# GpSimd's row of ones set ahead of the first gather, its column of ones set by VectorE, and the contraction weights spread in 13 operations in place of two

## The chip, the cores and the metric

The kernel runs on one core of one Trainium2 chip. The metric is device time in microseconds (us) of one execution; a median over several executions is given. The engines of the core are called PE (TensorE), DVE (VectorE), ACT (ScalarE), POOL (GpSimd) and SP (SyncE), as in the profile.

## The reference, cut to what matters

A recommendation model's tower for a batch of 512 items. 26 embedding tables are looked up (26 rows of 64 values for each item), the rows are projected to 128 values and layer-normalised, contracted over the 26 features with weights `Wsi` to 32 rows, normalised again, and multiplied pairwise with each other and with a dense row; the products go through a linear layer and a small MLP.

```python
e = jnp.stack([tbl_0[ids[:, 0]], ..., tbl_25[ids[:, 25]]], axis=1)        # (512, 26, 64)
x = layer_norm(dense_t @ Wd.T, gd, bd)
y = layer_norm(jnp.einsum('bnd,ed->bne', e, Ws), gs, bs)
y = jnp.einsum('bne,pn->bep', y, Wsi)                                     # 26 features -> 32
y = jnp.swapaxes(layer_norm(y, gsi, bsi), 1, 2)
T = jnp.concatenate([x[:, None, :], y], axis=1)                           # (512, 33, 128)
Z = jnp.einsum('bnd,bmd->bnm', T, T)
out = layer_norm(Z[:, TRIL_I, TRIL_J] @ Wl.T, gl, bl) * mask
h = jnp.maximum(jnp.concatenate([out, r_dense_t], axis=1) @ W_top1 + b_top1, 0.0)
y = jnp.maximum(h @ W_top2 + b_top2, 0.0) @ W_top3
```

## The kernel before

The batch is worked off in 16 units (`u` from 0 to 15), four to each tile of 128 items. The lookups of a tile fill 26 blocks of 128 rows in the buffer `emb`; each block is fetched by one indirect transfer issued by POOL (line 321), 104 in all. The first unit of a tile has 8 of them and the other three have 6 each, so units 0 to 14 end with the 98th gather. Semaphore `gathered[u]` counts them.

Each unit passes these stages. PE transposes its blocks (line 339), ACT copies the result (line 644), PE multiplies by the quadratic form (line 348), DVE multiplies and sums (lines 838 and 842), ACT takes the root (line 649), and DVE scales the blocks of `emb` in place (line 850, a `tensor_tensor` whose two inputs both lie in SBUF). PE then contracts the features (line 368) with the weight tile `sel`, ACT copies (line 655), PE expands (lines 382 and 390), DVE and ACT normalise (lines 858 and 868), PE forms the products of pairs (line 407) and rearranges them (line 422), and the linear layers follow (lines 435 to 489). The order of work on each engine is written out by hand in a loop over `i` from -2 to 16; the transposes of unit `i + 2`, the contraction of unit `i + 1` and the products of unit `i - 1` stand in one pass. Unit u's transposes are therefore in the pass `i = u - 2`.

Two set-up parts bear on the change. POOL, ahead of its gathers, sets three tiles: `zx` to zero (line 311), `mx` to zero (line 313), and the column `PR + 1` of every row of `tt` to one (line 315; 512 elements in each partition, 34 elements apart). It then waits for the row numbers `idx`, which DVE makes at line 916. After the eighth gather it sets one row of `zx` to one (line 325), and goes on with the gathers. `tt`'s ones are first read by PE in `x_sums` and `gram`, the row of `zx` by `flat_linear`, and `mx` is filled by DVE in `z_weights`.

DVE makes `sel` from the centred weights `wsel` and a mask, 13 chunks of 6 x 32 elements in each partition, both inputs in SBUF (line 939). Chunks 0 to 3 (768 elements), which the contraction of unit 0 needs, are made in one operation after `g_blocks`; chunks 4 to 12 (1728 elements), which the contraction of unit 1 needs, in one operation in the pass `i = -2`, right after the scaling of unit 0's blocks. `z_weights` and its eight small operations follow it.

In the pass `i = 2` ACT has four `scale_merged` operations on the weights `mw`, which wait for transfers of SP's queue, and which stand ahead of `embt_copy(4)`, on which unit 4's quadratic form waits.

Of the kernel before, what the change touches and what calls it, by code (L numbers as in the profile page):

```python
# [36 lines left out]
PR = 32  # L37
# [10 lines left out]
NCH = HALF * NF // P  # L48
# [4 lines left out]
CHUNKS = [range(0 if m == 0 else (UR * m * NF - 1) // P + 1, (UR * (m + 1) * NF - 1) // P + 1)  # L53
          for m in range(UPT)]
# [35 lines left out]
def build(nc, table, lookups, starts, pack_a, pack_b, bsrep, wdt, denset, wlt, w1, w2, out):  # L90
    with ExitStack() as ctx:  # L91
        def sb(name, shape, dt=F32):
            return ctx.enter_context(nc.sbuf_tensor(name, shape, dt))
# [4 lines left out]
        def sem(name):  # L98
            return ctx.enter_context(nc.semaphore(name))
# [5 lines left out]
        def pa(name, rows=slice(0, P)):  # L105
            lo, hi = COL_A[name]
            return a_sb[rows, lo:hi]

        def pb(name, rows=slice(0, P)):
# [19 lines left out]
        tt = sb("tt", [P, B, YC])  # L129
        zq = [sb(f"zq{i}", [P, ZC, GSL]) for i in range(2)]  # L130
        zx = sb("zx", [P, B])
# [20 lines left out]
        sel = sb("sel", [P, NCH, SW, PR])  # L152
# [42 lines left out]
        ld_rel, ld_first, ld_a, ld_b, ld_x, ld_w1, ld_w2, ld_dt, ld_bs, cleared = (  # L195
            sem(n) for n in ("ld_rel", "ld_first", "ld_a", "ld_b", "ld_x", "ld_w1", "ld_w2", "ld_dt",
                              "ld_bs", "cleared"))
        ld_wl = [sem(f"ld_wl{h}") for h in range(2)]
        ld_wr = sem("ld_wr")
        dense_done, dense_ready, h1_added = sem("dense_done"), sem("dense_ready"), sem("h1_added")  # L200
# [22 lines left out]
        def kof(u):  # L223

            t, m = divmod(u, UPT)
            return (t * NCH + CHUNKS[m][0]) * 2, 2 * len(CHUNKS[m])
# [81 lines left out]
        @block.gpsimd  # L308
        def _(pool):

            pool.memset(zx[:, :], 0.0).then_inc(cleared, 1)
            pool.wait_ge(cleared, 1)
            pool.memset(mx[:, :, :], 0.0).then_inc(cleared, 1)
            pool.wait_ge(cleared, 2)
            pool.memset(tt[:, :, PR + 1], 1.0).then_inc(cleared, 1)
            pool.wait_ge(cleared, 3)
            pool.wait_ge(idx_ready, 1)
            for u in range(NU):
                k0, nk = kof(u)
                for k in range(k0, k0 + nk):  # L320
                    pool.indirect_dma_start(emb[:, k, :], None, table,  # L321
                                            bass.IndirectOffsetOnAxis(ap=idx[:, k:k + 1], axis=0)
                                            ).then_inc(gathered[u], 16)
                if u == 0:
                    pool.memset(zx[96:97, :], 1.0).then_inc(cleared, 1)


        @block.tensor
        def _(pe):
# [13 lines left out]
            def quadratic(u):  # L343

                pe.wait_ge(embt_ready, u + 1)
                _, nk = kof(u)
                for c in range(nk // 2):
                    mm = pe.matmul(pq[:, c * P:(c + 1) * P], embt[u % 2][:, c * P:(c + 1) * P], g2[:, :],  # L348
                                   start=True, stop=True)
                mm.then_inc(q_done, 1)  # L350
# [42 lines left out]
            def gram(u):  # L393
                t, m = divmod(u, UPT)
                pe.wait_ge(t_ready, 2 * u + 2)
                if u == 0:
                    pe.wait_ge(setup_a, AS["xt"])
                    pe.wait_ge(cleared, 3)
                    pe.wait_ge(dense_ready, KH)
                if u:  # L400
                    pe.wait_ge(z_ready, u)
                    pe.wait_ge(zx_ready, u)
                for s in range(2):
                    for j in range(UR):
                        b = t * TILE + s * HALF + UR * m + j
                        q, slot = j % 4, s * 4 + j // 4
                        mm = pe.matmul(pg[32 * q:32 * q + 32, slot * YC:(slot + 1) * YC],  # L407
                                       tt[:, b, 0:PR], tt[:, b, :], start=True, stop=True)
                mm.then_inc(gram_done, 1)
# [16 lines left out]
            def flat_linear(t, g):  # L426

                if g == 0:
                    pe.wait_ge(z_ready, UPT * (t + 1))
                    if t:  # L430
                        pe.wait_ge(znt_ready, t)
                    else:
                        pe.wait_ge(setup_v, V["mw"])
                if g < NK:
                    pe.matmul(po[:, :], zs[t % 2][:, g, :], mw[:, g, :], start=(g == 0), stop=False)  # L435
                else:
                    pe.wait_ge(zx_ready, UPT * (t + 1))
                    if t == 0:
                        pe.wait_ge(setup_a, AS["wx"])
                        pe.wait_ge(cleared, 4)  # L440
                    pe.matmul(po[:, :], zx[:, t * TILE:(t + 1) * TILE], mw[:, g, :], start=False, stop=True
                              ).then_inc(o_done, 1)

# [88 lines left out]

            def x_sums():
                pe.wait_ge(setup_a, AS["xt"])
                pe.wait_ge(cleared, 3)
                pe.wait_ge(dense_ready, KH)

                pe.matmul(ph[64:65, 0:B], tt[:, 0, PR + 1:YC], tt[:, :, PR], start=True, stop=True).then_inc(setup_pe, 1)
# [21 lines left out]
            for i in range(-2, NU + 1):  # L560
# [4 lines left out]
                if 0 <= i - 1 < NU:  # L565
                    gram(i - 1)
# [7 lines left out]
                if i == -1:  # L574
                    x_sums()
                    expand_bias(0)
                    expand(0)
                if 0 <= t and k == 1:
                    flat_linear(t, 2)
# [11 lines left out]
                if 0 <= t and k == 1:  # L591
                    flat_linear(t, 3)
# [10 lines left out]
                if 0 <= t and k == 0:  # L603
                    flat_linear(t, 0)
                    flat_linear(t, 1)
# [31 lines left out]
        def _(act):  # L637
            def embt_copy(u):
                act.wait_ge(tr_done, u + 1)
                if u >= 2:  # L640
                    act.wait_ge(q_done, u - 1)
                _, nk = kof(u)
                n = nk // 2 * P
                act.activation(embt[u % 2][:, 0:n], pq[:, 0:n], ACT.Copy).then_inc(embt_ready, 1)  # L644
# [187 lines left out]
        def _(dve):  # L832
# [75 lines left out]
            def done(name, ins, needed=True):  # L908
                ins.then_inc(setup_v, 1)
                if needed:  # L910
                    dve.wait_ge(setup_v, V[name])

            def row_numbers():
                dve.wait_ge(ld_rel, 16)
                dve.wait_ge(ld_first, 16)
                dve.tensor_tensor(idx[:, :], rel[:, :, :, :].rearrange("p t c s -> p (t c s)"),
                                  first[:, :, :, :].rearrange("p t c s -> p (t c s)"), ALU.add).then_inc(idx_ready, 1)

            def centre_ws():

                dve.wait_ge(ld_a, 16)
                done("wsum1", dve.tensor_reduce(mean1[:, :], pa("wst"), AX.X, ALU.add))
                done("wmean1", dve.tensor_scalar(mean1[:, :], mean1[:, :], 1.0 / E, None, ALU.mult))
                done("wsc", dve.tensor_scalar(wsc[:, :], pa("wst"), mean1[:, :], None, ALU.subtract))

            def centre_wsi():

                wssel = pa("wssel").rearrange("p (c q) -> p c q", q=PR)
                done("selsum", dve.tensor_reduce(wm[:, :], wssel, AX.X, ALU.add))
                done("selmean", dve.tensor_scalar(wm[:, :], wm[:, :], 1.0 / PR, None, ALU.mult))  # L930
                done("selc", dve.tensor_tensor(wsel[:, :, :], wssel,
                                               wm[:, :].unsqueeze(2).broadcast_to([P, NCH, PR]), ALU.subtract))

            def spread_wsi():
                done("sel0", spread(CHUNKS[0]))

            def spread(chunks):
                c = slice(chunks[0], chunks[-1] + 1)
                return dve.tensor_tensor(
                    sel[:, c, :, :], wsel[:, c, :].unsqueeze(2).broadcast_to([P, len(chunks), SW, PR]),  # L940
                    pa("selmask").rearrange("p (c j) -> p c j", j=SW)[:, c, :].unsqueeze(3)
                    .broadcast_to([P, len(chunks), SW, PR]), ALU.mult)

            def spread_wsi_rest():
                done("sel", spread(range(CHUNKS[1][0], NCH)))

            def g_blocks():
                dve.wait_ge(setup_pe, PES["g"])
# [117 lines left out]
                                  dsum[:, :, t * TILE:(t + 1) * TILE], ALU.add).then_inc(h1_added, 1)  # L1066

            row_numbers()
            centre_ws()
            centre_wsi()  # L1070
            g_blocks()
            spread_wsi()
            expand_weights()
            wsi_sums()
# [5 lines left out]
            for i in range(-2, NU + 1):  # L1080
# [25 lines left out]
                if i == -2:  # L1106
                    spread_wsi_rest()
                    z_weights()
# [95 lines left out]
```

## Time and profile before

| | us |
|---|---|
| median of 3 executions | 177.34 (177.25 to 177.42) |
| the profiled execution, its device time | 177.81 |
| its span in the trace | 176.0 |
| PE busy | 148.4 (84%) |
| DVE busy | 114.8 (65%) |
| POOL busy | 104.0 (59%) |
| ACT busy | 68.6 (39%) |

The span is what the trace covers; the device time of the same execution holds 1.8 us more. "Busy" for POOL counts the work of its gathers and memsets, and not the short pauses between two gathers, so that an engine at 59% can still be one that never rests while it has gathers left.

### The profile page before, as it was taken

The numbers are of one execution on the slowest core, as the hardware profiler recorded it, in microseconds if no ns is written. First come the engines' busy times: TensorE is split into PE (matmuls) and PEld (weight loads), VectorE is DVE, ScalarE is ACT, GpSimd is POOL, SyncE is SP. The second block draws the span as 40 slices with busy tenths as digits, with TensorE's granted clock in tenths as the row PEclk, the third lists the DMA queues.
The fourth block names the chain that finished last, engine by engine and source line by source line (L and its number), as shares of the span: only waits on it lengthen the run. The fifth ranks groups of instructions, "written<-read, shape, count | busy, mean of one in ns | idle before, by whom it ended". The sixth has DMA issues, their size and how long they took to land.

```text
span 176.0 us, 5300 instructions
## 1 busy us (share of the span) xinstructions
PE 148.4 (84%) x2211; PEld 101.5 (58%) x2211; DVE 114.8 (65%) x269; ACT 68.6 (39%) x184; POOL 104.0 (59%) x112
## 2 busy tenths in 40 slices
PE   0598899978754998998989899979989998879594
PEld 0473545455434567555677666657856656664592
DVE  0788493988357869668897745869785559740410
ACT  2102755024486345335342534443343536420121
POOL 6777787777777777777777777777777100000000
PEclk9999999999996599999999999999999999999999
DMA  5955765673311355111111111111111000000000
GB/s 168 330 181 187 219 185 145 146 161 80 77 27 32 88 147 149 29 27 23 33 25 34 26 30 26 32 28 28 27 33 25 16 0 4 4 6 0 0 0 0
DMA packets 6965, 12.21 MB, mean 69 GB/s; under 512 B 2445, under 2 KB 2701, under 8 KB 6718
## 3 DMA queue, kind: packets, MB, share of 16 engines
q1 hardware_dynamic: 3470, 8.41, 15.9%
q0 software_dynamic: 3328, 3.41, 10.1%
q8 instruction: 17, 0.28, 0.6%
q10 hardware_dynamic: 144, 0.05, 0.2%
q14 instruction: 6, 0.05, 0.1%
HBM read 11.87 MB, written 0.00 MB: 67 GB/s over the span
## 4 chain that ended last, share of the span: by engine, by line
POOL 53%; issue 19%; PE 17%; DVE 4%; DMA 3%; ACT 2%; POOLq 1%; ACTq 0%; DVEq 0%
POOL emb L321 53%; PE po L435 4%; PE ph L481 3%; DMA emb<-table,idx 2%; DMA first<-starts 1%; PE ph L469 1%; PE pv L390 1%; PE pq L348 1%; PE pg L422 1%; DVE vary L858 1%; PE pg L407 1%; DVE wl L890 1%; PE pw L469 1%; PE pw L368 1%; POOLq L91 1%
## 5 line engine op out<-in xcount | busy, mean ns | idle before, releaser
L321 POOL DMA_INDIRECT emb<-table,idx x104 | 100.8, 969 | 32.1 <-issue 31.2
L858 DVE TENSOR_REDUCE vary<-sq 128x16 f32<-128x512 f32 x32 | 20.4, 677 | 11.0 <-ACT sq L661 11.0
L368 PE MATMUL pw<-sel,emb 128*128 128x192 f32 (+4 forms) x128 | 21.8, 314 | 2.4 <-DVE emb L850 1.9
L661 ACT ACTIVATE sq<-pv 128x512 f32<-128x512 f32 x32 | 17.3, 592 | 13.0 <-PE pv L390 13.0
L368 PEld LDWEIGHTS pw<-sel,emb 128*128 128x128 f32 x128 | 19.3, 192 | 5.0 <-DVE emb L850 3.2
L348 PE MATMUL pq<-g,embt 128*128 128x128 f32 x104 | 16.1, 296 | 5.8 <-ACT embt L644 5.2
L868 DVE TENSOR_TENSOR tt<-pv,invy 128x512 f32<-128x512 f32 x32 | 20.6, 686 | 0.5
L838 DVE TENSOR_TENSOR prod<-pq,emb 128x384 f32<-128x384 f32 (+1 forms) x16 | 9.5, 591 | 16.7 <-PE pq L348 16.6
L407 PEld LDWEIGHTS pg<-tt 128*32 128x32 f32 x1024 | 12.1, 112 | 13.8 <-issue 13.2
L348 PEld LDWEIGHTS pq<-g,embt 128*128 128x128 f32 x104 | 14.0, 202 | 9.0 <-ACT embt L644 6.4
L649 ACT ACTIVATE std<-var,a_sb 128x6 f32<-128x6 f32 (+1 forms) x16 | 4.8, 300 | 33.2 <-DVE var L842 33.2
L390 PE MATMUL pv<-wt,wvf 64*128 64x512 f32 x64 | 17.2, 618 | 0.0
L435 PE MATMUL po<-mw,dts 128*128 128x512 f32 x32 | 16.0, 611 | 0.4 <-ACT dts L683 0.4
L407 PE MATMUL pg<-tt 128*32 128x34 f32 x1024 | 14.7, 203 | 0.8 <-issue 0.8
L339 PE MATMUL pq<-a_sb,emb 128*128 128x128 f32 x52 | 8.8, 283 | 4.6 <-DMA emb<-table,idx 4.6
L655 ACT ACTIVATE wt<-pw 128x512 f32<-128x512 f32 x16 | 9.4, 586 | 6.4 <-PE pw L368 4.6
L339 PEld LDWEIGHTS pq<-a_sb,emb 128*128 128x128 f32 x52 | 5.9, 143 | 9.1 <-DMA emb<-table,idx 6.6
L644 ACT ACTIVATE embt<-pq 128x384 f32<-128x384 f32 (+1 forms) x16 | 8.2, 514 | 7.0 <-PE pq L339 7.0
L667 ACT ACTIVATE stdy<-vary,a_sb 128x32 f32<-128x32 f32 x16 | 5.1, 321 | 12.3 <-DVE vary L858 12.3
L850 DVE TENSOR_TENSOR emb<-emb,inv 128x384 f32<-128x384 f32 (+1 forms) x16 | 9.5, 592 | 0.5
L469 PE MATMUL ph<-wl,w1s 128*128 128x128 f32 x72 | 9.8, 281 | 0.0
L842 DVE TENSOR_REDUCE var<-prod 128x6 f32<-128x384 f32 (+1 forms) x16 | 9.4, 586 | 0.6
(138 smaller groups left out, 198.3 us busy)
## 6 DMA issues: line engine op xcount, KB each, us to landing
wl<-wlt SPq DMA_DIRECT2D x8, 256.0 KB, 2.9
emb<-table,idx POOLq DMA_INDIRECT x104, 2.5
mw<-wlt SPq DMA_DIRECT2D x4, 256.0 KB
wb<-wlt SPq DMA_DIRECT2D x3, 256.0 KB, 3.6
w1s<-w SPq DMA_DIRECT2D x3, 256.0 KB
b_sb<-pack_b SPq DMA_DIRECT2D x1, 648.5 KB, 6.5
dts<-denset SPq DMA_DIRECT2D x1, 512.0 KB, 4.7
w1s<-w SPq DMA_DIRECT2D x1, 512.0 KB, 7.2
```

The lines of the kernel that those rows point to most:

```text
L321: pool.indirect_dma_start(emb[:, k, :], None, table, bass.IndirectOffsetOnAxis(ap=idx[:, k:k + 1], axis=0)).then_inc(gathered[u], 16)
L339: mm = pe.transpose(pq[:, c * P:(c + 1) * P], emb[:, k0 + 2 * c:k0 + 2 * c + 2, :].rearrange("p s d -> p (s d)"), pa("ident"))
L348: mm = pe.matmul(pq[:, c * P:(c + 1) * P], embt[u % 2][:, c * P:(c + 1) * P], g2[:, :], start=True, stop=True)
L368: mm = pe.matmul(pw[(t * UPT + mm_) % 2][:, (lo - UR * mm_) * PR:(hi - UR * mm_) * PR], lhs, sel[:, c, lo - b0:hi - b0, :].rearrange("p j ...
L390: pe.matmul(pv[:, s, :], wvf[half, :], wt[u % 2][half, :], start=False, stop=True).then_inc(v_done, 1)
L407: mm = pe.matmul(pg[32 * q:32 * q + 32, slot * YC:(slot + 1) * YC], tt[:, b, 0:PR], tt[:, b, :], start=True, stop=True)
L435: pe.matmul(po[:, :], zs[t % 2][:, g, :], mw[:, g, :], start=(g == 0), stop=False)
L469: mm = pe.matmul(h1_sums(t, o), w1s[:, c, o * P:(o + 1) * P], znt[:, c, :], start=(c == 0 and t < NT - 1), stop=(c == KD - 1), skip_group_ ...
L661: act.activation(sq[:, s, :], pv[:, s, :], ACT.Square, scale=float(PR) ** -0.5).then_inc(sq_ready, 1)
L838: dve.tensor_tensor(prod[:, 0:nk * D], pq[:, 0:nk * D], emb[:, k0:k0 + nk, :].rearrange("p k d -> p (k d)"), ALU.mult).then_inc(prod_ready, 1)
L858: dve.tensor_reduce(vary[u % 2][:, s * UR:(s + 1) * UR], sq[:, s, :].rearrange("p (b q) -> p b q", q=PR), AX.X, ALU.add).then_inc(vary_rea ...
L868: dve.tensor_tensor(tt[:, b:b + UR, 0:PR], pv[:, s, :].rearrange("p (b q) -> p b q", q=PR), invy[u % 2][:, s * UR:(s + 1) * UR].unsqueeze( ...
```

## The change

POOL's memset of the `zx` row moves from behind the eighth gather to a place between its two clearing memsets, ahead of every gather. The memset of `tt`'s column leaves POOL and is done by DVE right behind the row numbers, with a semaphore of its own, `ones_set`. The two operations at line 939 become 4 and 9 operations of one chunk (192 elements in each partition); nothing waits between those of one group. `gram(0)` and `x_sums` wait for `ones_set` in place of `cleared`, and `flat_linear` of the first tile for the third memset in place of the fourth.

```diff
+        ones_set = sem("ones_set")
...
             pool.memset(zx[:, :], 0.0).then_inc(cleared, 1)
             pool.wait_ge(cleared, 1)
+            pool.memset(zx[96:97, :], 1.0).then_inc(cleared, 1)
+            pool.wait_ge(cleared, 2)
             pool.memset(mx[:, :, :], 0.0).then_inc(cleared, 1)
-            pool.wait_ge(cleared, 2)
-            pool.memset(tt[:, :, PR + 1], 1.0).then_inc(cleared, 1)
             pool.wait_ge(cleared, 3)
             pool.wait_ge(idx_ready, 1)
             for u in range(NU):
...
-                if u == 0:
-                    pool.memset(zx[96:97, :], 1.0).then_inc(cleared, 1)
...
-                    pe.wait_ge(cleared, 3)
+                    pe.wait_ge(ones_set, 1)
...
-                        pe.wait_ge(cleared, 4)
+                        pe.wait_ge(cleared, 3)
...
+            def ones_column():
+                dve.memset(tt[:, :, PR + 1], 1.0).then_inc(ones_set, 1)
+
...
             def spread_wsi():
-                done("sel0", spread(CHUNKS[0]))
+                for c in CHUNKS[0]:
+                    last = spread([c])
+                done("sel0", last)
...
             def spread_wsi_rest():
-                done("sel", spread(range(CHUNKS[1][0], NCH)))
+                for c in range(CHUNKS[1][0], NCH):
+                    last = spread([c])
+                done("sel", last)
...
             row_numbers()
+            ones_column()
             centre_ws()
```

## Rows read from the trace of the kernel before

**Rows 1.** The page: granted clock in 40 slices, and the chain that ended last.

```profile
PEclk9999999999996599999999999999999999999999
...
POOL 53%; issue 19%; PE 17%; DVE 4%; DMA 3%; ACT 2%; POOLq 1%; ACTq 0%; DVEq 0%
```

**Rows 2.** PE in order of time: start, us, line, what, [idle before, releaser].

```profile
55.31 2.08 PE L348 MATMUL pq<-g,embt 128*128 128x128 f32 x8 [3.08 <-ACT embt L644]
...
83.25 0.66 PE L339 MATMUL pq<-a_sb,emb 128*128 128x128 f32 x4 [0.86 <-DMA emb<-table,idx]
...
98.34 0.55 PE L339 MATMUL pq<-a_sb,emb 128*128 128x128 f32 x3 [0.35 <-DMA emb<-table,idx]
...
115.82 0.65 PE L339 MATMUL pq<-a_sb,emb 128*128 128x128 f32 x4 [1.21 <-DMA emb<-table,idx]
...
131.43 0.55 PE L339 MATMUL pq<-a_sb,emb 128*128 128x128 f32 x3 [0.81 <-DMA emb<-table,idx]
...
139.97 0.49 PE L339 MATMUL pq<-a_sb,emb 128*128 128x128 f32 x3
```

**Rows 3.** POOL in order of time, its memsets and some of its 104 gathers.

```profile
2.34 1.06 POOL L315 MEMSET tt<- 128x512 f32 x1
4.30 1.09 POOL L321 DMA_INDIRECT emb<-table,idx  x1 [0.91 <-DVE idx L916]
...
8.20 1.18 POOL L321 DMA_INDIRECT emb<-table,idx  x1 [0.30 <-issue]
...
13.43 0.94 POOL L321 DMA_INDIRECT emb<-table,idx  x1 [0.30 <-issue]
14.41 0.52 POOL L325 MEMSET zx<- 1x512 f32 x1
15.09 0.95 POOL L321 DMA_INDIRECT emb<-table,idx  x1 [0.16 <-issue]
...
21.34 0.94 POOL L321 DMA_INDIRECT emb<-table,idx  x1 [0.30 <-issue]
22.59 2.23 POOL L321 DMA_INDIRECT emb<-table,idx  x1 [0.30 <-issue]
...
33.94 1.01 POOL L321 DMA_INDIRECT emb<-table,idx  x1 [0.30 <-issue]
...
80.42 1.26 POOL L321 DMA_INDIRECT emb<-table,idx  x1 [0.30 <-issue]
...
120.84 1.04 POOL L321 DMA_INDIRECT emb<-table,idx  x1 [0.30 <-issue]
...
128.44 0.94 POOL L321 DMA_INDIRECT emb<-table,idx  x1 [0.30 <-issue]
```

**Rows 4.** DVE in order of time, around the two spreads and two late scalings.

```profile
4.54 0.29 DVE L922 TENSOR_REDUCE mean<-a_sb 128x1 f32<-128x128 f32 x1 [1.13 <-DMA a_sb<-pack_a]
...
7.60 0.96 DVE L939 TENSOR_TENSOR sel<-wsel,a_sb 128x768 f32<-128x768 f32 x1
9.23 0.29 DVE L969 TENSOR_TENSOR wvf<-wsc,b_sb 128x128 f32<-128x128 f32 x1 [0.67 <-DMA b_sb<-pack_b]
...
21.44 0.69 DVE L850 TENSOR_TENSOR emb<-emb,inv 128x512 f32<-128x512 f32 x1
22.05 1.95 DVE L939 TENSOR_TENSOR sel<-wsel,a_sb 128x1728 f32<-128x1728 f32 x1
...
28.56 1.28 DVE L858 TENSOR_REDUCE vary<-sq 128x16 f32<-128x512 f32 x2 [2.37 <-ACT sq L661]
...
33.58 0.56 DVE L850 TENSOR_TENSOR emb<-emb,inv 128x384 f32<-128x384 f32 x1
34.06 0.18 DVE L1026 TENSOR_TENSOR win<-b_sb 128x31 f32<-128x31 f32 x1
...
80.30 0.56 DVE L850 TENSOR_TENSOR emb<-emb,inv 128x384 f32<-128x384 f32 x1
```

More of the change, by code:

```diff
@@ L534, in x_sums @@
                 pe.wait_ge(setup_a, AS["xt"])
-                pe.wait_ge(cleared, 3)
+                pe.wait_ge(ones_set, 1)
                 pe.wait_ge(dense_ready, KH)
```

## The prediction, made before the change was run

> **What bounds the kernel now.** I read the page first, then PE's waits in order of time, then every gather of POOL, then DVE beside them. On the page, the chain that ended last lies on POOL for 53% of the span, and "issue", most of it the short pause between two gathers, is another 19% [rows 1]. PE shows 84% busy, so the first question is who bounds it. Four times in the second half it stands before a unit's transposes until a gather lands: 0.86 us at unit 8, 0.35 at unit 10, 1.21 at unit 12 and 0.81 at unit 14 [rows 2]. Behind unit 14 there is no such wait: unit 15's transposes start at 139.97 right behind other work of PE. So the end of the kernel hangs on when the 98th gather, the last of unit 14, lands. It starts at 128.44 [rows 3]; PE starts at 131.43, and the remaining 44.6 us of the span follow from there. What brings the 98th gather forward brings the end forward, as long as PE can follow.
>
> The reader is to see the rhythm of POOL: a gather takes 0.94 or 0.95 and the next starts 0.30 later, a step of 1.25 us, and some gathers take longer [rows 3]. From the first start at 4.30 to the 98th at 128.44 are 124.1 us for 97 steps, and 97 x 1.25 is 121.2. The 2.9 us over that are the stalls, and the change is aimed at them.
>
> **What the long gathers have in common.** The gather at 22.59 took 2.23 and ended at 24.82; DVE's large spread ran from 22.05 to 24.00 [rows 3, 4]. The one at 8.20 ended at 9.38, the small spread at 8.56. The one at 33.94 ended at 34.95, the scaling of `emb` at 34.14; the one at 80.42 ended at 81.68, the scaling at 80.86. All four gathers ended 0.81 or 0.82 after the end of a `tensor_tensor` with both inputs in SBUF. So a gather needs, about 0.12 into its own time (0.94 less 0.82), something that such an operation holds until its end. The gather at 21.34 has that moment at 21.46, just after a scaling started at 21.44, and took 0.94: in the first instants nothing is held yet. From the others it is held at latest 0.24 in (80.42 + 0.12 against 80.30) [rows 3, 4]; where between 0.02 and 0.24 it begins is open.
>
> The Trainium skill (SBUF — State Buffer, "Who interferes with whom") says that a DVE instruction with two SBUF inputs contends with a GpSimd instruction that reads SBUF, since the second input comes through a read interface both share. The trace agrees, if a gather's reading of `idx` is that read. The same section infers that `tensor_tensor` leaves descriptor generation alone; taken by itself that makes the spreads harmless, which is the third rival below.
>
> **The row of zx.** In line, the memset at 14.41 lets the gather after it start at 15.09 where it would have started at 14.67 (13.43 + 1.25 less rounding): 0.42 us of POOL's path go [rows 3]. At its new place it costs 0.52, with 0.05 between memsets, ahead of the first gather. There the column's memset of 1.06 goes at the same time, so POOL is done at about 2.86 and not at 3.40, still ahead of `idx` [rows 3]. Without that cover it would cost 0.57.
>
> **The first gather.** It starts 0.91 after POOL's last memset, and the row names `idx` as what released it; memset and `idx` end within 0.02 of each other [rows 3]. `idx` comes when it did. If all of the 0.9 follows `idx`, nothing is gained. The other bound is the 0.30 between gathers: if the rest of the 0.91 were POOL's own and could go on during the wait, up to 0.6 would be gained. I take 0, since the row names `idx`. A loss is excluded as long as POOL is done by then.
>
> **The ones column on DVE.** 512 elements with a stride are not shown on DVE. Bounds: about 0.6 (the step between one operation of 512 elements and the next, 21.44 to 22.05) and 1.06 (POOL's own) [rows 3, 4]. DVE is idle for 1.13 until `pack_a` lands at 4.54, so both ends are hidden. If that cover were gone, it would delay `centre_ws` and not a gather. PE's wait for `ones_set` is over some 20 us before `x_sums`.
>
> **The spreads.** From 0.56 for 384 elements and 0.69 for 512 the slope is 1.0 ns an element, so 192 elements take 0.36. An operation without a wait starts 0.08 before its forerunner's end (22.05 against 22.13), so pieces come every 0.28. Four take 4 x 0.28 + 0.08 = 1.2 in place of 0.96, nine take 2.6 in place of 1.95: DVE loses 0.24 and 0.65 [rows 4]. The first is hidden by the 0.67 of idle until `pack_b` at 9.23. The second pushes `z_weights` back, which runs into 2.37 of idle ahead of 28.56. Without these covers the sum would be at most 0.9 on DVE, and still not on POOL.
>
> The Trainium skill (VectorE: DVE Perf Modes, on the TRN2 errata) speaks against this part: a fixed latency per instruction, which it wants spread over 512 elements or more. By its price of 58 cycles at 0.96 GHz the 11 added instructions would cost an estimated 0.7 us of DVE. The rows make it 0.9.
>
> What POOL gains: the gather at 8.20 loses 0.24 and the one at 22.59 loses 1.29 (each against 0.94), 1.53 together [rows 3]. With pieces, a gather waits at most for the rest of one, 0.36 less the 0.02 to 0.24 in which nothing is held, so 0.12 to 0.34. Three gathers fall into the two trains (about 1.2 and 2.6 long, one gather each 1.25), and the `tensor_tensor`s of `z_weights`, moved by 0.65, can meet one more. Bounds: 0 and 3 x 0.34 = 1.0. I take 0.15, since a piece is held for only the last part of its 0.36 and the mean rest is half of that.
>
> **Later stalls.** Five gathers from 33.94 to 120.84 are long, by 0.8 together, all beside a scaling of `emb` [rows 3]. The gathers shift by another amount than DVE, so these meetings are dealt anew. With 14 scalings held for some 0.4 of each 1.25, a third meets a gather and costs 0.2 on average, 0.9 in all. I take no change, with 0.4 either way.
>
> **Does PE follow?** Not everywhere, and it need not. At unit 4 PE waits 3.08 for ACT, whose queue holds `scale_merged` until SP's transfers are in; this stays where it is [rows 2]. So PE gets to unit 8 at 82.39 as before (83.25 - 0.86) and gains only those 0.86. To unit 10 it needs 14.74 (97.99 - 83.25), so it is there at 97.13; to unit 12 16.27 (114.61 - 98.34), so at 113.40. A gather path 1.8 shorter lands at 114.02: PE waits again, and the whole gain is in. To unit 14 it needs 14.80 (130.62 - 115.82), at 128.82, and the gather lands at 129.63. The gain reaches the end in full up to 2.42 us (115.82 - 113.40). SP's wait for `gathered[5]` ends earlier too, with its transfers of `w1s` needed much later.
>
> **Sum.** 0.42 + 1.53 - 0.15 = 1.80 us. The profiled execution would go from 177.81 to 176.0 (span 174.2). It was 0.47 over the median of 177.34; the gain is taken from the median: **175.5 us**.
>
> **The rivals.**
> *The train holds throughout (slower).* Pieces overlap by 0.08, and if what is held passes from one to the next, a gather waits for the whole train. The one at 22.59 comes some 0.6 earlier, at 22.0, meets a train from about 21.8 to 24.4, and stalls 2.3 in place of 1.29; the one at 8.20 stalls 0.45 in place of 0.24. That is 1.2 lost against 0.42 gained: 178.1. It decides for slower from a train stall of about 2.0 in all. Against it: the gather at 33.94 ended 0.81 after the scaling, though the next `tensor_tensor` with SBUF inputs had started at 34.06 and ran to 34.24 [rows 3, 4]. But that one had only 31 elements.
> *PE or new meetings eat part.* If the stalls dealt anew cost 0.4 more, and pieces another 0.4, or if PE's low clock, seen in the two slices behind its long wait at unit 4 [rows 1, 2], comes at another place: a gain of about 1.0, 176.3.
> *The spreads are not what stalls the gathers.* Then only the memset's 0.42 is left: 176.9. Four equal distances to the ends of such operations speak against it.
> *More.* The first gather starts up to 0.6 earlier, or fewer meetings: 2.1 to 2.6, about 175.0. The landing of the 98th gather also took 2.99 from its start, against 2.83 for the 60th (80.42 to 83.25) [rows 2, 3].
>
> **How the numbers follow.** Forecast 0.68, train 0.06, part eaten 0.12, spreads harmless 0.05, more 0.09. The forecast's own range is 175.0 to 176.0 (0.15 to 0.3 on the pieces, 0.4 on the meetings). The range for 8 in 10 runs from the middle of "more" to the part eaten, 174.9 to 176.5; the train and the harmless spreads, 0.11, are left out. A measurement here tells 0.2%, 0.35 us, from no change. Faster by more: 0.68 + 0.12 + 0.09 and half of the harmless case, 0.91. Slower is the train, 0.06. Same is 0.03.
>
> **What the profile after would show.** The first gather at 4.3; gathers 1.25 apart through the eighth and ninth; no gather over about 1.2 between 7 and 26; the 98th starting near 126.6; PE's waits for a gather at units 12 and 14 still there; DVE's nine pieces in about 2.6. I am wrong if a gather still takes 2 us near 22, if the first starts later, or if PE no longer waits at unit 14, so that the gain ended before it.

## The result, and the profile after

The changed kernel takes 176.26 us (median of 22 executions, 175.43 to 180.55) against 177.43 of before on the same chips; the ratio is 0.9933, with a 95% interval of 0.991 to 0.9956. That is 1.2 us faster (0.8 to 1.6) where 1.8 was forecast. The median lies in the wide range given, 174.9 to 176.5, and outside the forecast's own, 175.0 to 176.0; it is where the rival "PE or new meetings eat part" put it, at 176.3. Run twice more beside other kernels, it had ratios of 0.9899 (0.9858 to 0.9939), so 1.8 us, and 0.9925 (0.9889 to 0.9961), so 1.3 us. The ratios here and below leave out executions in a second, slower state of the core and the medians do not, so the two need not agree to the last digit.

The profiled execution is not a typical one: 177.74 us, span 175.9, hardly less than the 176.0 of before. The page says where to look first: its row of the granted clock has a second dip near the end, which [rows 1] has not, while the chain has the same shape.

```profile
PEclk9999999999965999999999999999999999999879
...
POOL 53%; issue 19%; PE 18%; DVE 4%; DMA 3%; ACT 2%; POOLq 1%; ACTq 0%; DVEq 0%
```

POOL of the changed kernel, the counterpart of [rows 3]:

```profile
1.32 0.52 POOL L314 MEMSET zx<- 1x512 f32 x1
...
4.26 1.09 POOL L322 DMA_INDIRECT emb<-table,idx  x1 [1.41 <-DVE idx L915]
...
8.15 1.12 POOL L322 DMA_INDIRECT emb<-table,idx  x1 [0.30 <-issue]
...
13.32 0.94 POOL L322 DMA_INDIRECT emb<-table,idx  x1 [0.30 <-issue]
14.57 0.94 POOL L322 DMA_INDIRECT emb<-table,idx  x1 [0.30 <-issue]
...
20.86 1.39 POOL L322 DMA_INDIRECT emb<-table,idx  x1 [0.30 <-issue]
22.55 1.05 POOL L322 DMA_INDIRECT emb<-table,idx  x1 [0.30 <-issue]
...
51.36 1.33 POOL L322 DMA_INDIRECT emb<-table,idx  x1 [0.30 <-issue]
...
127.33 0.94 POOL L322 DMA_INDIRECT emb<-table,idx  x1 [0.30 <-issue]
```

DVE of the changed kernel, the counterpart of [rows 4]:

```profile
3.84 0.48 DVE L919 MEMSET tt<- 128x512 f32 x1 [0.48 <-issue]
...
7.56 1.17 DVE L943 TENSOR_TENSOR sel<-wsel,a_sb 128x192 f32<-128x192 f32 x4
10.38 0.29 DVE L975 TENSOR_TENSOR wvf<-wsc,b_sb 128x128 f32<-128x128 f32 x1 [1.65 <-DMA b_sb<-pack_b]
...
20.74 0.69 DVE L849 TENSOR_TENSOR emb<-emb,inv 128x512 f32<-128x512 f32 x1
21.34 2.50 DVE L943 TENSOR_TENSOR sel<-wsel,a_sb 128x192 f32<-128x192 f32 x9
...
27.77 1.28 DVE L857 TENSOR_REDUCE vary<-sq 128x16 f32<-128x512 f32 x2 [1.67 <-ACT sq L660]
...
51.12 2.74 DVE L1063 SCALAR_TENSOR_TENSOR mw<-wb,gmb,mw 128x512 f32<-128x512 f32 x4 [0.17 <-ACT mw L770]
```

The reader is to see four things. The ninth gather follows the eighth by 1.25 us with no memset between them. The stall of 1.29 us [rows 3] is down to 0.10 (22.55). A new one has come one gather earlier: 20.86 took 1.39, more than the 1.2 that the prediction allowed there, and ended 0.82 behind the end of the scaling of unit 0's blocks, which in [rows 3, 4] a gather had just slipped past. And a gather at 51.36 took 1.33 beside the four merges of `mw`, `SCALAR_TENSOR_TENSOR`s whose two tensors both lie in SBUF. The 98th gather starts at 127.33, 1.1 us earlier than before.

PE of the changed kernel, the counterpart of [rows 2], with one row of the tail:

```profile
53.46 2.07 PE L347 MATMUL pq<-g,embt 128*128 128x128 f32 x8 [1.54 <-ACT embt L643]
...
82.09 0.66 PE L338 MATMUL pq<-a_sb,emb 128*128 128x128 f32 x4 [2.09 <-DMA emb<-table,idx]
...
97.21 0.55 PE L338 MATMUL pq<-a_sb,emb 128*128 128x128 f32 x3 [0.28 <-DMA emb<-table,idx]
...
114.71 0.66 PE L338 MATMUL pq<-a_sb,emb 128*128 128x128 f32 x4 [1.26 <-DMA emb<-table,idx]
...
129.78 0.55 PE L338 MATMUL pq<-a_sb,emb 128*128 128x128 f32 x3 [0.21 <-DMA emb<-table,idx]
...
168.14 2.11 PE L468 MATMUL pw<-wl,w1s 128*128 128x128 f32 x12
```

Unit 14's transposes start 1.65 us earlier than in [rows 2], but the span is only 0.1 shorter. The clock took the rest: the same 12 matmuls of the tail take 1.50 us in the second profile of this kernel (below), and from unit 14's transposes to the end of the span are 46.2 us here and 44.6 there.

### The profile page after: what moved, and what is told of

It reads as the page before. It is cut to its first block, busy times and chain, and to the rows that moved or that the text cites. A ratio compares the mean times of both kernels' runs of the same rounds, so it can differ in the third digit from the quotient of the medians.

```text
span 175.9 us, 5311 instructions
## 1 busy us (share of the span) xinstructions
PE 148.8 (85%) x2211; PEld 102.4 (58%) x2211; DVE 116.0 (66%) x281; ACT 68.7 (39%) x184; POOL 102.3 (58%) x111
## 4 chain that ended last, share of the span: by engine, by line
POOL 53%; issue 19%; PE 18%; DVE 4%; DMA 3%; ACT 2%; POOLq 1%; ACTq 0%; DVEq 0%
POOL emb L322 53%; PE po L434 4%; PE ph L480 3%; DMA emb<-table,idx 1%; DMA first<-starts 1%; PE ph L468 1%; PE pw L468 1%; PE pv L389 1%; PE pq L347 1%; PE pq L468 1%; PE ph L488 1%; PE pg L421 1%; DVE vary L857 1%; PE pg L406 1%; DVE wl L889 1%
## 5 line engine op out<-in xcount | busy, mean ns | idle before, releaser
L338 PE MATMUL pq<-a_sb,emb 128*128 128x128 f32 x52 | 9.3, 294 | 6.3 <-DMA emb<-table,idx 6.3
```

Of the source, the lines that this page charges most:

```text
L338: mm = pe.transpose(pq[:, c * P:(c + 1) * P], emb[:, k0 + 2 * c:k0 + 2 * c + 2, :].rearrange("p s d -> p (s d)"), pa("ident"))
```

## The experiments

Stalls are counted below as what the long ones of the gathers up to the 98th, without the first, took over 0.945 us: 2.4 us in the kernel before, 1.8 in the profile shown above.

**The changed kernel again** (no edit).

> The changed kernel again, beside the others on one chip: 1.2 us under before, ratio 0.993. If the clock of TensorE is high in the tail, its span is near 174.3 us in place of 175.9; the gathers start at the same moments within 0.1 us until 50 us.

Measured: 175.49 us, ratio 0.9899 (0.9858 to 0.9939), span 173.4. PE's rows of unit 14 and of the tail:

```profile
128.86 0.55 PE L338 MATMUL pq<-a_sb,emb 128*128 128x128 f32 x3 [0.34 <-DMA emb<-table,idx]
...
166.24 1.50 PE L468 MATMUL pw<-wl,w1s 128*128 128x128 f32 x12
```

The 98th gather starts at 126.41 and the stalls are 0.8 us, of which no gather near 21 or 51 us has over 0.13. The starts agree with those of the first profile to 0.1 us only up to 20.8 us (then 22.21 against 22.55), not up to 50 as expected. The same code thus met 1.8 us of stalls in one execution and 0.8 in another: some tenths of a microsecond decide which operation of VectorE a gather meets.

**Only the memsets**, the spreads left in two operations:

```diff
             def spread_wsi():
-                for c in CHUNKS[0]:
-                    last = spread([c])
-                done("sel0", last)
+                done("sel0", spread(CHUNKS[0]))
...
             def spread_wsi_rest():
-                for c in range(CHUNKS[1][0], NCH):
-                    last = spread([c])
-                done("sel", last)
+                done("sel", spread(range(CHUNKS[1][0], NCH)))
```

> The two memsets moved as in the change, the spreads left in two operations. Theory (a gather waits for a two-input operation of VectorE): POOL gains the 0.42 us of the memset behind the eighth gather and keeps both stalls, of about 0.2 and 1.3 us, near 8 and 22 us, though their sizes may differ a little as the gathers start at other moments; time 0.4 us under before, ratio 0.998. Rival (all of the 1.2 us come from POOL's memsets): 1.2 us under before, ratio 0.993, with or without the stalls.

Measured: ratio 0.9988 (0.9955 to 1.0021), within noise of no change. DVE and POOL beside the two spreads:

```profile
8.10 0.96 DVE L941 TENSOR_TENSOR sel<-wsel,a_sb 128x768 f32<-128x768 f32 x1
...
8.49 1.38 POOL L322 DMA_INDIRECT emb<-table,idx  x1 [0.30 <-issue]
...
22.58 1.95 DVE L941 TENSOR_TENSOR sel<-wsel,a_sb 128x1728 f32<-128x1728 f32 x1
22.70 2.65 POOL L322 DMA_INDIRECT emb<-table,idx  x1 [0.30 <-issue]
```

Both stalls are there and larger, 0.44 and 1.70 in place of 0.24 and 1.29, since the gathers meet the operations earlier. What the moved memset gives, the longer meetings take back; later meetings are long in this profile too, 2.7 us against 0.9 before. The rival that the memsets alone make the gain is out. What they give by themselves, 0.2 us by the ratio, cannot be told from nothing or from the 0.42 expected.

**Only the pieces**, the memsets left as before (the two hunks above, put into the kernel before).

> The spreads in 13 operations, the memsets left as they were. Theory: the two stalls beside the spreads fall from 1.53 us to under 0.4, no other gather there takes over 1.2 us; what later gathers lose beside other two-input operations changes by up to 0.7 either way; time 0.5 to 1.2 us under before, ratio 0.993 to 0.997. Rival (the gain is POOL's memsets): no change.

Measured: 176.96 us, ratio 0.9942 (0.9911 to 0.9974), 1.0 us faster. One of the two trains, with the gather beside it:

```profile
8.45 1.17 DVE L941 TENSOR_TENSOR sel<-wsel,a_sb 128x192 f32<-128x192 f32 x4
9.29 1.14 POOL L321 DMA_INDIRECT emb<-table,idx  x1 [0.30 <-issue]
```

Beside the trains of pieces are 0.42 us of stalls in place of 1.53. The pieces carry most of the 1.2 us of the change. On the same chip the changed kernel was 1.8 us faster; the intervals of the two ratios overlap, so what the memsets add to the pieces is not resolved.

**One early spread, its mask in PSUM or in SBUF.** Both twins make all 13 chunks in one operation at the place of the first; they differ in where the mask is read. ACT copies it to `pq` in PSUM, which PE's transposes write later, so that PE waits for the spread before unit 0's transposes. The edit of early_psum; early_sbuf keeps the mask's line as it was and has neither the copy nor that wait:

```diff
+                    pe.wait_ge(setup_v, V["sel0"])
...
+                act.activation(pq[:, 0:NCH * SW], pa("selmask"), ACT.Copy).then_inc(mask_set, 1)
...
             def spread_wsi():
-                for c in CHUNKS[0]:
-                    last = spread([c])
-                done("sel0", last)
+                dve.wait_ge(mask_set, 1)
+                done("sel0", spread(range(NCH)))
...
-                    pa("selmask").rearrange("p (c j) -> p c j", j=SW)[:, c, :].unsqueeze(3)
+                    pq[:, 0:NCH * SW].rearrange("p (c j) -> p c j", j=SW)[:, c, :].unsqueeze(3)
...
-                    spread_wsi_rest()
```

> The changed kernel with one spread of all 13 chunks (2496 elements, about 2.8 us) at the place of the first, its mask copied to PSUM by ACT, so that the operation has one input in SBUF. Theory (the second SBUF input is what blocks a gather): the two or three gathers beside it take 0.95 us each although the operation is the longest of all; POOL gains 0.3 us against the changed kernel, and VectorE has 2.5 us less to do near 21 us; time 0 to 0.5 us under the changed kernel. Rival (any long VectorE operation, or its length, blocks): a gather near 8.2 us takes up to 2.9 us, and the time is 1.5 us over the changed kernel.

> The twin of early_psum: one spread of all 13 chunks at the place of the first, but with the mask read from SBUF. Theory: the gather near 8.2 us waits for the end of an operation of about 2.75 us and takes up to 2.9 us in place of 0.95; POOL starts every later gather up to 1.9 us later than in early_psum; time about 1.5 us over early_psum, which had 0.990 of before, so 0.997 to 1.000. Rival (the place of the spread, not the second SBUF input, made early_psum free of the stall): gathers of 0.95 us beside it, time as early_psum.

Measured with the mask in PSUM: ratio 0.9898 (0.9849 to 0.9948), the same as the changed kernel's 0.9899 on that chip. DVE and POOL:

```profile
7.29 2.75 DVE L945 TENSOR_TENSOR sel<-wsel,pq 128x2496 f32<-128x2496 f32 x1
8.17 0.94 POOL L323 DMA_INDIRECT emb<-table,idx  x1 [0.30 <-issue]
9.42 0.95 POOL L323 DMA_INDIRECT emb<-table,idx  x1 [0.30 <-issue]
```

With the mask in SBUF: ratio 0.9992 (0.9958 to 1.0026). DVE and POOL:

```profile
8.85 2.76 DVE L941 TENSOR_TENSOR sel<-wsel,a_sb 128x2496 f32<-128x2496 f32 x1
...
9.42 3.00 POOL L322 DMA_INDIRECT emb<-table,idx  x1 [0.30 <-issue]
```

The operation is the same and as long, though it starts at another moment. With one input in PSUM two gathers run beside it unhurt, and so do two more in each of two later profiles with this spread (0.94 or 0.95 us each); with both in SBUF a gather waits 2.06 us and ends 0.81 behind its end. The second input in SBUF is the cause, and neither the length nor the place. This is the pair that settles it. The Trainium skill (SBUF — State Buffer, "Who interferes with whom") states this for a GpSimd instruction that reads SBUF, and the trace agrees; its inference that `tensor_tensor` leaves descriptor generation alone does not carry to these gathers, of which one took 3.00 us here. The times differ by about 1.6 us. How much of that is the stall itself is open: in the profile of early_sbuf PE waits for no gather from unit 4 on. It had waited 2.33 us for unit 1's, late by the stall, and its granted clock was at the lower level behind that, in the slices from 17.6 to 26.4 us, where early_psum's was not:

```profile
PEclk9999659999999589999999999999999999999999
```

**More work for POOL**, to see whether the end still hangs on it:

```diff
+                if 7 <= u < 11:
+                    if u > 7:
+                        pool.wait_ge(pad_set, u - 7)
+                    pool.memset(pad[:, :], 0.0).then_inc(pad_set, 1)
```

> The changed kernel, with four memsets of 128x256 (a scratch tile) on POOL, one behind the gathers of each of the units 7, 8, 9 and 10: about 0.15 us each, 0.6 us in all by the 512-element memset that cost 0.42 at 0.52 busy. Theory (the end hangs on the 98th gather): PE waits longer for the gathers of units 10, 12 and 14, and the time is 0.5 to 0.7 us over the changed kernel (ratio to before 0.993 to 0.994 against its 0.990). Rival (PE had become the bound by then): no difference to the changed kernel.

Measured: 177.42 us, ratio 1.0003 (0.9966 to 1.004). POOL around the second of the four memsets:

```profile
79.62 0.94 POOL L324 DMA_INDIRECT emb<-table,idx  x1 [0.30 <-issue]
80.55 0.34 POOL L330 MEMSET pad<- 128x256 f32 x1
81.05 0.95 POOL L324 DMA_INDIRECT emb<-table,idx  x1 [0.16 <-issue]
```

The step over a memset is 1.43 in place of 1.25, so four cost 0.72. The kernel came out slower than the changed one by 0.7 to 1.0% across chips, 1.2 to 1.8 us. The direction is the theory's; the size is more than the 0.5 to 0.7 expected, and what is over 0.72 is not explained by this run (its profile has 1.9 us of stalls, as many as the first profile of the changed kernel). PE's waits did not grow at three units as expected: it waits 1.19 at unit 12 and 0.28 at unit 14, and at unit 10 not at all.

What speaks more plainly for the theory is a comparison over the profiles. In nine of them PE waits for the gather of unit 14 and its clock is high behind it:

| profile | 98th gather starts | unit 14's transposes | span | between them, and to the end (from unrounded times) |
|---|---|---|---|---|
| before | 128.44 | 131.43 | 176.0 | 2.99, 44.6 |
| memsets only | 130.30 | 132.78 | 177.3 | 2.48, 44.6 |
| pieces only | 127.70 | 130.11 | 174.7 | 2.41, 44.6 |
| more work for POOL | 128.13 | 130.59 | 175.2 | 2.46, 44.6 |
| changed, second | 126.41 | 128.86 | 173.4 | 2.45, 44.6 |
| changed, third | 126.57 | 129.03 | 173.6 | 2.45, 44.6 |
| early, PSUM | 126.78 | 129.20 | 173.8 | 2.42, 44.6 |
| early, PSUM, all in pieces | 126.34 | 128.80 | 173.5 | 2.46, 44.7 |
| early, PSUM, all in pieces (second) | 126.19 | 128.66 | 173.4 | 2.47, 44.7 |

Over 4 us of difference in POOL's path the end follows the 98th gather within 0.2 us, but for the kernel before, whose landing took half a microsecond more than all the others. The table holds only where PE waits at unit 14. In the profiles of early_sbuf and of the next kernel it does not: its transposes start at 131.20 and 130.84, right behind other work, with the 98th gather at 128.32 and 128.02. There PE itself had become the bound, and both have one more stretch of low clock ahead of unit 14 than the second profile of the changed kernel.

**All operations in pieces**, also the scalings of `emb` (128 elements each) and the merges (256 each):

```diff
-                dve.tensor_tensor(emb[:, k0:k0 + nk, :], emb[:, k0:k0 + nk, :],
-                                  inv[:, k0:k0 + nk].unsqueeze(2).broadcast_to([P, nk, D]), ALU.mult
-                                  ).then_inc(scaled, 1)
+                for k in range(k0, k0 + nk, 2):
+                    last = dve.tensor_tensor(emb[:, k:k + 2, :], emb[:, k:k + 2, :],
+                                             inv[:, k:k + 2].unsqueeze(2).broadcast_to([P, 2, D]), ALU.mult)
+                last.then_inc(scaled, 1)
```

> The changed kernel, with each scaling of emb in operations of 128 elements (3 or 4 in place of one of 384 or 512) and each merge of mw in two operations of 256. Theory: no gather takes over 1.15 us; the sum of what gathers take over 0.945 us up to the 98th falls from 1.0 to 2.0 us (two profiles of the changed kernel) to under 0.8; VectorE is 0.15 to 0.25 us slower in each unit's path. POOL gains 0.3 to 1.2 us, but PE waited only 0.2 to 0.3 us for the gather of unit 14, so the time falls by 0 to 0.4 us against the changed kernel. Rival (shorter POOL goes straight to the end): as much as POOL gains, 0.3 to 1.2 us.

The merges' edit, not shown, halves them in the same way. Measured: 176.48 us, ratio 0.9901 (0.9862 to 0.9941), which cannot be told from the changed kernel. (The execution profiled took 177.49.) The expectation that no gather takes over 1.15 failed. DVE and POOL near 22 us:

```profile
21.45 2.50 DVE L944 TENSOR_TENSOR sel<-wsel,a_sb 128x192 f32<-128x192 f32 x9
...
22.45 2.32 POOL L322 DMA_INDIRECT emb<-table,idx  x1 [0.30 <-issue]
```

The gather ended at 24.77, 0.82 behind the end of the whole train (23.95), and not of the piece it met. The stalls sum to 2.5 us.

**Six trains, free or with a wait between the pieces**, made to see how often that is (the pieces are worked out again, with the same values):

```diff
+                n = 0
+                for k in range(6):
+                    for c in range(CHUNKS[1][0], NCH):
+                        last = spread([c])
+                        if c == NCH - 1:
+                            n += 1
+                            last.then_inc(train, 1)
+                            dve.wait_ge(train, n)
+                done("sel", spread([NCH - 1]))
```

The second kernel has the increment and the wait behind every piece.

> The changed kernel with the second train of nine spreads done six times over (the same values again), nothing waiting within a train and one wait behind each. It costs VectorE some 13 us near 22 us, so its time says nothing; what counts is POOL's gathers beside the trains, about ten. In one profile (all_pieces) a gather that met such a train 51 ns behind the start of a piece, while the piece before it still ran, waited 1.37 us for the end of the whole train; seven profiles show gathers let in at the end of the piece they met. Theory A (a gather that comes in the overlap of two pieces can lose to the whole train): with about a third of the time in overlaps, two or three of the ten take over 1.5 us. Theory B (that one was an accident): none takes over 1.2 us.

> The twin of trains_free, with a wait for each piece before the next, so that no two overlap. Theory A and B both: no gather beside the trains takes over 1.2 us, each ends 0.82 us behind the end of the piece that it met; pieces come every 0.38 us in place of 0.27, so more of the ten gathers may pass without any wait.

Measured, free: the first of the six trains on DVE, and POOL beside it.

```profile
22.25 2.50 DVE L944 TENSOR_TENSOR sel<-wsel,a_sb 128x192 f32<-128x192 f32 x9
```

```profile
22.41 1.01 POOL L323 DMA_INDIRECT emb<-table,idx  x1 [0.31 <-issue]
23.72 1.84 POOL L323 DMA_INDIRECT emb<-table,idx  x1 [0.30 <-issue]
25.87 0.95 POOL L323 DMA_INDIRECT emb<-table,idx  x1 [0.30 <-issue]
```

The gather at 23.72 waits until the train is over at 24.75 and ends 0.81 behind that; the others of the twelve beside the trains take at most 1.16. With waits, 16 of 17 gathers took 0.94 or 0.95, and one 1.13. That is no proof for the waits, since the pieces and the gathers had fallen in step: 14 of the 16 came about 0.16 us into a piece, where the gather is let in and the piece takes longer instead, 0.42 or 0.43 in place of 0.36 (two pieces, each in a window of its own, and the gather):

```profile
21.89 0.36 DVE L944 TENSOR_TENSOR sel<-wsel,a_sb 128x192 f32<-128x192 f32 x1
...
22.28 0.42 DVE L944 TENSOR_TENSOR sel<-wsel,a_sb 128x192 f32<-128x192 f32 x1
22.32 0.94 POOL L323 DMA_INDIRECT emb<-table,idx  x1 [0.30 <-issue]
```

The meeting has two ways: when the gather comes first, VectorE waits for it, by up to 0.07 us. So of the two theories put down for the free run, A holds in part: a gather can lose to a whole train, once in this run where two or three times were expected, and the overlap is not what picks it, as this gather met its piece at the same phase as four others that were let in. Over all profiles with free trains of `sel`'s pieces, 21 gathers had to wait and 2 of them lost to the train. What picks them is open, and so is whether waits between the pieces prevent it: only one gather of that run had to wait at all.

**The early spread from PSUM, with all else in pieces** (the edits of early_psum and all_pieces together), the version that the experiments point to, run twice, the second time beside the changed kernel on one chip.

> early_psum with the same pieces for the scalings and merges: the fewest stalls of all, sum over 0.945 us under 0.6 us, 98th gather near 126.0 us. Time 0 to 0.5 us under early_psum if PE can follow, the same or a little over it if the longer path on VectorE (0.2 us in each unit) is what PE then waits for.

> The changed kernel once more, as the partner of the next run: ratio to before 0.990 to 0.993.

> The best version so far again, beside the changed kernel on one chip: ratio to before 0.986, so 0.7 to 1.2 us under the changed kernel. If its lead came from the chip, the two are within 0.3 us.

Measured: 175.20 us and ratio 0.9861 (0.9814 to 0.9907) the first time; 175.45 and 0.9887 (0.9838 to 0.9935) the second, where the changed kernel had 176.16 and 0.9925 (0.9889 to 0.9961). By the medians it is 0.7 us ahead in the same session, the lower end of the 0.7 to 1.2 expected, and the intervals overlap, so that it leads the changed kernel is likely and not settled; that it beats the kernel before is. Its stalls are 0.9 and 0.6 us, where under 0.6 was expected, with the 98th gather at 126.34 and 126.19. PE still waits at unit 14, in the second run:

```profile
128.66 0.55 PE L340 MATMUL pq<-a_sb,emb 128*128 128x128 f32 x3 [0.29 <-DMA emb<-table,idx]
```

## Why the prediction was right, and where it was not

**What bounds the kernel.** Right for the change itself: the end follows the 98th gather in the nine profiles of the table, and in the first profile of the changed kernel up to the clock's dip. The 98th gather was to start near 126.6; it starts at 127.33, 126.41 and 126.57 in the three profiles. In the profiles of early_sbuf and of all operations in pieces PE had become the bound.

**The cause of the long gathers.** Right, and shown by the twins that differ in where the mask lies (and in PE's wait that comes with it). The moment from which an operation holds a gather up was left open between 0.02 and 0.24; from the unrounded starts, most gathers that met a piece of `sel` up to about 0.16 into it passed (three waited, at 0.14, 0.15 and 0.16), and all from 0.17 on waited. One that passes late lengthens the piece, which the prediction did not have.

**The memsets.** The row's memset costs 0.52 ahead of the first gather, and the ninth gather now follows the eighth in 1.25 (14.57 against 13.32). The first gather starts at 4.26 against 4.30, 0.90 behind `idx` as before, though POOL had been free for 1.41: the 0.9 belong to what follows `idx`. The column cost DVE 0.48, under the 0.6 given as its lower end; it is hidden, with 0.25 of idle left behind it.

**The spreads.** Pieces of 0.35, trains of 1.17 and 2.50, against 1.2 and 2.6, so VectorE lost 0.76 us where the sum had 0.9. The stalls beside them are 0.28 in the profile shown (0.18 and 0.10) where 0.15 was taken, so 1.25 of the 1.53 are gained.

**The step that missed in size: the later stalls.** They were taken as unchanged, with 0.4 either way. In the profile shown the meetings outside the two spreads are 1.56 us against 0.90 before, 0.66 more: 0.44 at the scaling of unit 0, 0.39 and 0.08 at the merges, while others went. In the second and third profiles of the same kernel they are 0.6, so 0.3 less. The rival at 176.3 took 0.4 more for such meetings; the first profile bears that out and the other two do not, so that it names the measured median is in part chance. The term has a spread of 1 us over three profiles of one kernel. The merges, at line 1057 of the kernel before, had been left out of the count of 14 scalings: they have two SBUF inputs as well, and only happened to cost the two gathers that met them there no more than 0.01 us.

**A rival with a part in it.** That a train holds throughout was given 0.06 and argued against by one row. It is no rule, but 2 gathers in 21 did lose to the whole train, at 1.37 and 0.90 us each. The row at 33.94 showed what happens most of the time and could not show that it always does.

**PE follows.** One step was wrong and did no harm. Unit 4's quadratic form was to stay where it is, behind `scale_merged` and its transfers. But in the profile of before ACT starts those operations without any wait, right behind its other work:

```profile
52.23 2.55 ACT L771 ACTIVATE mw<-mw,gma 128x512 f32<-128x512 f32 x4
```

So they could come earlier: the quadratic form starts at 53.46 in place of 55.31, and PE is ready for unit 8 at 80.00, where 82.39 was forecast, and waits 2.09 for its gather. The rest was right in what counts: PE waits at units 12 and 14 for 1.26 and 0.21. It had 0.8 to spare at unit 14 by the prediction's sum and has 0.2 to 0.3, because the landing of 2.99 in the profile of before, which the sum took over, was 0.5 longer than in any other profile. The same 0.5 is in the spans, which fell by 2.6 and 2.4 us in the second and third profile, more than the gather's start moved (2.0 and 1.9). PE's gain was not capped, but the margin is thinner than forecast: POOL could give little more before PE becomes the bound.

**The clock.** That it may dip elsewhere stood among the rivals. It did so in the profiled execution, with the tail's matmuls at the lower level, and cost 1.6 us of its span. Not every execution has it, so what is missing between the 1.2 us measured and the 1.8 forecast cannot be split between this and the stalls dealt anew; that split stays open. The gain itself is not the clock's: among the executions with a mean granted clock of 0.978 or more, the medians are 175.3 us against 177.4 of before where the changed kernel was run again (5 and 8 executions), and 175.7 against 177.2 where it was run a third time (8 and 6).

## What to carry to other kernels

Where GpSimd issues gathers back to back and they set the end, look beside each long one for a VectorE operation with two SBUF inputs: the excess is then the rest of that operation. Move one of its inputs to PSUM, or cut it in pieces; moving either engine's work by some tenths of a microsecond only deals the meetings anew, and it takes several profiles to see what a version gives. A kernel's own stalls in a single profile are one draw, so a saving read from one stall is worth its average over draws and not its size in that one. A gain of the issuing engine also ends where another engine becomes the bound: here PE had 0.2 to 0.3 us to spare.

## What the runs showed of the hardware that was not expected

Gathers of 128 rows step at 1.25 us through a `tensor_tensor` of 2.75 us if one of its inputs is in PSUM, and wait up to 2.06 us if both are in SBUF. `SCALAR_TENSOR_TENSOR` with two SBUF tensors does the same (0.39 us at 51.36). A gather that waits is mostly let in at the end of the operation it met even if the next has started, but in 2 of 21 cases only when the whole train of overlapping operations had ended. The other way round, a gather that comes within about 0.16 us of the operation's start is mostly let in, and the operation can take up to 0.07 us longer.
